# Programs of three engines written out lap by lap in a two-layer graph kernel

## Chip, cores and metric

One core of a Trainium2 chip runs the whole program. The metric is the time of one execution on the device in microseconds (us); the number to compare is the median of several runs.

## What is computed

Two relational graph convolutions over 3125 nodes with 128 features, 50000 edges sorted by target node and 4 edge types:

```python
ew = (edge_weight - edge_weight.min()) / (edge_weight.max() - edge_weight.min() + 1e-08)
# conv(x, W, root, bias):
xj = x[src]
m = 0
for r in range(4):
    m = m + (edge_type == r)[:, None] * (xj @ W[r])
m = m * ew[:, None]
out = segment_sum(m, dst, 3125) + x @ root + bias
# the whole:
h = relu(layernorm(x))
h = relu(conv(h, W1, root1, b1))
h = conv(h, W2, root2, b2)
return x + h
```

## The kernel before

Edges are cut into 392 tiles of 128, four tiles to a group, four groups (slots 0 to 3) to a lap. Each of the two layers runs 24 laps (LAPS) and two groups more. Nodes are cut into 25 blocks of 128. The kernel is written engine by engine, each engine with a program of its own, and the engines meet by semaphores only. Within a program the order is that of the text.

- **POOL** issues one indirect DMA per tile (`gather_tile`, L329) that brings the 128 source rows of the tile from HBM into `gathered`. The last tile of slots 1, 2 and 3 is left to PE (from lap 2 on in layer 0, from lap 0 on in layer 1), so a lap has 13 gathers. Each slot's gathers wait for its index (`slot_indexed`).
- **ACT** does for each slot, once PE has summed the slot's previous group: copies the four tiles' source numbers (`place_index`, L392), then builds the four selection matrices with two activations a tile (`build_select`, L407 and L414). Per lap it also copies the source numbers that PE will spread (`place_cols`, L401), a transposed block (`take_cols`) and in layer 0 the finished block (`new_block`).
- **PE** multiplies, per slot, the gathered rows with the selections into `window_ps` (`sum_group`, L766, 8 weight loads a slot). For the tiles that are not gathered by DMA it spreads the source numbers (`spread_sources`, L808, into `other_block_ps`), and multiplies one-hot matrices with the node table (`gather_piece`, L793, two pieces a slot of 13 and 12 blocks, into `edge_ps` for slot 1 and `gather_ps` for slots 2 and 3). Once a lap it multiplies one finished node block (L822 to L848). PE's program is written out over all laps.
- **DVE** adds each window into `sums` at a column that depends on data: `window_cols` (L570) loads a value from `first_nodes` into a register and splits it into two column numbers; `add_window` (L576 to L580) waits and adds. It builds the one-hot matrices (`build_piece`, L593 to L599, six a lap) and joins the two halves of the product (`join_parts`, L606 to L610, three a lap). It also adds x in layer 1 (`result_block`, L624) and makes the remainder part of each new block in layer 0 (`split`, L618).

The order in DVE's lap is: load of a column, join of slot 1, the two adds of slot 0; load, **join of slot 2, one-hot piece 5**, first add of slot 1, **one-hot piece 0 of the next lap, join of slot 3, piece 1**, result or split, second add of slot 1, two loads, pieces 2 and 3, adds of slot 2, first add of slot 3, piece 4, second add. PE's lap is: slot 0, pieces 3 and 4, slot 1, `spread_sources` for the next lap, piece 5, a transpose, slot 2, pieces 0 and 1 of the next lap, slot 3, piece 2, the node block. `spread_sources` overwrites the numbers from which DVE builds one-hots, so it waits until DVE's piece 5 is done:

```python
if not is_static(lap) or lap > MATMUL_FROM[l]:
    pe.wait_ge(onehot_ready[l], piece_number(l, lap, 0))
```

Where the lap is a register (inside `Fori`), semaphore counts such as `(matmul_number(l, lap, s) + 1) * len(HALVES)` and addresses such as `ds(b * F, F)` are worked out by the engine's sequencer in each lap; where it is a Python integer they are constants in the instruction. `is_static(lap)` tells the two apart. In a layer DVE's loop covers laps 3 to 22, ACT's laps 2 to 23, POOL's laps 2 to 23 in layer 0 and 0 to 23 in layer 1; the laps beside these are written out already.

Of the kernel before, what the change touches and what calls it, by code (L numbers as in the profile page):

```python
# [46 lines left out]
LAPS = GROUPS // SLOTS  # L47
# [3 lines left out]
MATMUL_FROM = (2, 0)  # L51
# [5 lines left out]
def gnn_kernel(nc, x_rows, src, dst, window_base, edge_type, edge_weight,  # L57
# [11 lines left out]
    with ctx:  # L69
# [215 lines left out]
        def _(pool):  # L285
# [55 lines left out]
            for l in range(2):  # L341

                if l == 0:
                    pool.wait_ge(rows_stored, 16 * CHUNKS)
                else:
                    pool.wait_ge(regular_finish[0]["stored"], 16 * BLOCKS)
                    with if_irregular(pool):
                        pool.wait_ge(again_finish[0]["stored"], 16 * BLOCKS)
                for lap in range(MATMUL_FROM[l]):
                    for s in range(SLOTS):  # L350
                        gather(l, lap * SLOTS + s, s, lap)
                with pool.Fori(MATMUL_FROM[l], LAPS) as lap:
                    for s in range(SLOTS):
                        gather(l, lap * SLOTS + s, s, lap)
                if l == 0:

                    pool.wait_ge(irregular_ready, 1)
                    nc.gpsimd.partition_all_reduce(irregular_all[:, :], irregular[:, :], P,
                                                   bass.bass_isa.ReduceOp.max).then_inc(irregular_reduced, 1)
                gather(l, GROUPS - 2, 0, LAPS)  # L360

                pool.wait_ge(slot_indexed[l], GROUPS)
                for k in range(LAST_TILES):
                    gather_tile(l, 1, k, last_gathered[l][k])
                with if_irregular(pool):
                    with pool.Fori(0, FULL_TILES) as t:

                        pool.wait_ge(edge_indexed, t + l * FULL_TILES + 1)
                        pool.sem_inc(gathers_begun, 1)
                        nc.gpsimd.indirect_dma_start(  # L370
                            out=gathered[:, 0, 0, :], out_offset=None, in_=rows[l],
                            in_offset=bass.IndirectOffsetOnAxis(ap=edge_index[:, :], axis=0),
                        ).then_inc(edge_gathered, 16)

        @block.scalar
        def _(act):
# [80 lines left out]
            for l in range(2):  # L457
                fin = regular_finish[l]
                if l == 1:
                    place_cols(l, 0)  # L460
                    for s in range(SLOTS):
                        build_select(l, s, s, range(GROUP))
                    place_cols(l, 1)
                for s in range(SLOTS):
                    replace_index(l, SLOTS + s, s)
                with act.Fori(2, LAPS) as lap:
                    b = lap - 2
                    place_cols(l, lap)
                    replace_index(l, lap * SLOTS, 0)
                    replace_index(l, lap * SLOTS + 1, 1)  # L470
                    replace_index(l, lap * SLOTS + 2, 2)
                    take_cols(l, fin, b)
                    replace_index(l, lap * SLOTS + 3, 3)
                    new_block(l, fin, b)
                replace_index(l, GROUPS - 2, 0)
                replace_index(l, GROUPS - 1, 1)
                take_cols(l, fin, LAST - 2)

                act.wait_ge(last_turned, l + 1)
                nc.scalar.copy(last_cols[:, :, :], other_block_ps[:, P:3 * P].rearrange("p (k n) -> p k n", n=P)  # L480
                               ).then_inc(last_cols_taken, 1)
                new_block(l, fin, LAST - 2)
                if l == 0:

                    act.wait_ge(windows_summed[0], GROUPS)
                    for s in range(SLOTS):
                        place_index(1, s, s)
                new_block(l, fin, LAST - 1, other_block_ps)
                new_block(l, fin, LAST, turned_ps)
                if l == 0:  # L490

                    act.wait_ge(fin["multiplied"], BLOCKS)
                    nc.scalar.memzero(sums[:, LAST * BCOLS:]).then_inc(last_sums_cleared, 1)
                with if_irregular(act):
                    fin = again_finish[l]
                    with act.Fori(0, BLOCKS) as b:
                        take_cols(l, fin, b)
                        new_block(l, fin, b)

        @block.vector  # L500
        def _(dve):
# [158 lines left out]
            for l in range(2):  # L660
# [62 lines left out]
                    if l == 0 and is_static(lap) and lap == 1:  # L723
                        edge_regularity()

                lap_of_groups(0)
                lap_of_groups(1)
                lap_of_groups(2)
                with dve.Fori(3, LAPS - 1) as lap:
                    lap_of_groups(lap)  # L730
                lap_of_groups(LAPS - 1)
                ahead = [window_cols(g) for g in (GROUPS - 2, GROUPS - 1)]
                add_windows(l, GROUPS - 2, 0, ahead[0])
                result_block(l, fin, LAST - 2)
# [236 lines left out]
```

## Time and profile before

| what | value |
|---|---|
| time, median of 3 runs | 868.55 us (867.64 to 870.13) |
| profiled execution | 866.76 us, span 865.0 us |
| TensorE matmul busy | 793.3 us, 92% of the span |
| weight loads busy | 762.6 us, 88% |
| DVE busy | 654.0 us, 76% |
| ACT busy | 597.0 us, 69% |
| POOL busy | 624.5 us, 72% |

The span runs from the first to the last instruction of the profiled execution. [...] Sequencer work (registers, branches, semaphore waits, loads of a register) is not busy time of its engine; in rows its engine has a q (DVEq).

### The profile page before, as it was taken

The numbers are of one execution on the slowest core, as the hardware profiler recorded it, in microseconds if no ns is written. First come the engines' busy times: TensorE is split into PE (matmuls) and PEld (weight loads), VectorE is DVE, ScalarE is ACT, GpSimd is POOL, SyncE is SP. The second block draws the span as 40 slices with busy tenths as digits, with TensorE's granted clock in tenths as the row PEclk, the third lists the DMA queues.
The fourth block names the chain that finished last, engine by engine and source line by source line (L and its number), as shares of the span: only waits on it lengthen the run. The fifth ranks groups of instructions, "written<-read, shape, count | busy, mean of one in ns | idle before, by whom it ended". The sixth has DMA issues, their size and how long they took to land.

```text
span 865.0 us, 21391 instructions
## 1 busy us (share of the span) xinstructions
PE 793.3 (92%) x5940; PEld 762.6 (88%) x5940; DVE 654.0 (76%) x938; ACT 597.0 (69%) x1929; POOL 624.5 (72%) x678
## 2 busy tenths in 40 slices
PE   0138999999999999999988999999999999999998
PEld 0137999999999999999988899999999999999997
DVE  5227788788788788778838878878878878877882
ACT  5575677777777777777648677677767767767762
POOL 5577777777777777777736777777777777777773
PEclk9999999999999999999998999999999999999999
DMA  6222222222222222222221222222222222222221
GB/s 174 77 52 68 68 68 70 83 68 67 83 68 67 77 74 67 69 81 68 67 77 47 53 56 61 55 56 58 58 55 59 59 56 58 58 55 59 59 56 43
DMA packets 39005, 57.50 MB, mean 66 GB/s; under 512 B 11764, under 2 KB 25312, under 8 KB 38944
## 3 DMA queue, kind: packets, MB, share of 16 engines
q0 software_dynamic: 20608, 42.25, 18.7%
q1 hardware_dynamic: 17612, 13.48, 4.8%
q8 instruction: 51, 0.84, 0.4%
q10 hardware_dynamic: 724, 0.86, 0.4%
q14 instruction: 10, 0.08, 0.0%
HBM read 45.40 MB, written 4.84 MB: 58 GB/s over the span
## 4 chain that ended last, share of the span: by engine, by line
PE 82%; DVE 7%; issue 4%; POOL 4%; DVEq 1%; DMA 1%; ACT 0%; ACTq 0%; POOLq 0%; SPq 0%
PE gather_ps L793 31%; PE window_ps L766 17%; PE edge_ps L793 13%; PE block_ps L848 10%; DVE source_onehot L599 6%; PE other_block_ps L808 5%; PE block_ps L828 2%; PE block_ps L826 2%; POOL gathered L329 2%; DMA gathered<-rows,slot_index 1%; POOL h_rows L317 1%; PE other_block_ps L848 0%; POOL h_rows L322 0%; PE turned_ps L848 0%; DVE gathered L610 0%
## 5 line engine op out<-in xcount | busy, mean ns | idle before, releaser
L329 POOL DMA_INDIRECT gathered<-rows,slot_index x644 | 609.9, 947 | 213.9 <-issue 198.4
L599 DVE TENSOR_TENSOR source_onehot<-other_block_ps,node_id 128x1664 fp32r<-128x1664 f32 (+1 forms) x276 | 497.7, 1818 | 29.8 <-PE other_block_ps L808 24.3
L414 ACT ACTIVATE select<-select,weight,minus_weight 128x96 f32<-128x96 f32 x782 | 301.7, 456 | 39.1 <-ACT select L407 36.7
L793 PE MATMUL gather_ps<-parts,source_onehot 128*128 128x256 f32 x2300 | 309.6, 289 | 0.1
L793 PEld LDWEIGHTS gather_ps<-parts,source_onehot 128*128 128x128 f32 x2300 | 284.5, 190 | 0.3 <-DVE source_onehot L599 0.3
L766 PE MATMUL window_ps<-select,gathered 128*128 128x96 f32 x1564 | 207.8, 277 | 56.4 <-DMA gathered<-rows,slot_index 51.7
L766 PEld LDWEIGHTS window_ps<-select,gathered 128*128 128x128 f32 x1564 | 196.7, 197 | 58.8 <-issue 58.6
L407 ACT ACTIVATE select<-numbers,key 128x96 f32<-128x96 f32 x782 | 229.3, 364 | 9.4 <-DVE minus_weight L543 9.4
L580 DVE TENSOR_TENSOR sums<-sums,window_ps 128x96 f32 x392 | 98.6, 252 | 117.3 <-PE window_ps L766 86.2
L793 PE MATMUL edge_ps<-parts,source_onehot 128*128 128x256 f32 x1150 | 162.3, 293 | 4.6 <-DVE source_onehot L599 2.2
L793 PEld LDWEIGHTS edge_ps<-parts,source_onehot 128*128 128x128 f32 x1150 | 145.4, 193 | 13.6 <-DVE source_onehot L599 12.6
L392 ACT COPY slot_index<-src_sb 128x4 int32 (+1 forms) x196 | 37.3, 193 | 119.8 <-PE window_ps L766 119.7
L848 PE MATMUL block_ps<-W_sb,sums 128*128 128x128 f32 x368 | 93.3, 397 | 0.0
L848 PEld LDWEIGHTS block_ps<-W_sb,sums 128*128 128x128 f32 x368 | 89.4, 327 | 0.0
L610 DVE TENSOR_REDUCE gathered<-gather_ps 128x128 f32<-128x256 f32 x92 | 38.7, 420 | 32.8 <-PE gather_ps L793 31.2
L808 PE MATMUL other_block_ps<-identity,source_cols 128*128 128x128 f32 x276 | 43.3, 295 | 6.1 <-DVE source_onehot L599 2.7
L808 PEld LDWEIGHTS other_block_ps<-identity,source_cols 128*128 128x128 f32 x276 | 35.7, 196 | 12.0 <-issue 10.1
L401 ACT CAST source_cols<-src_sb 128x3 f32 (+1 forms) x46 | 8.9, 194 | 37.3 <-PE block_ps L848 32.7
L434 ACT ACTIVATE h_rows<-block_ps 128x128 f32 (+1 forms) x23 | 6.4, 277 | 31.2 <-PE block_ps L848 31.2
L828 PE MATMUL block_ps<-root_sb,block_cols 128*128 128x128 f32 x92 | 22.5, 326 | 0.0
L826 PE MATMUL block_ps<-b_sb,ones 1*128 1x128 f32 x92 | 22.2, 321 | 0.0
L610 DVE TENSOR_REDUCE gathered<-edge_ps 128x128 f32<-128x256 f32 x46 | 19.3, 419 | 0.6 <-issue 0.6
(79 smaller groups left out, 160.8 us busy)
## 6 DMA issues: line engine op xcount, KB each, us to landing
gathered<-rows,slot_index POOLq DMA_INDIRECT x644, 2.5
sums<-zeros SPq DMA_DIRECT2D x24, 256.0 KB, 2.8
x_sb<-x_rows SPq DMA_DIRECT2D x5, 320.0 KB, 5.1
rows<-h_rows SPq DMA_DIRECT2D x5, 320.0 KB, 2.9
rows<-h_rows SPq DMA_DIRECT2D x24, 64.0 KB
out_rows<-h_rows SPq DMA_DIRECT2D x24, 64.0 KB
W_sb<-W ACTq DMA_DIRECT2D x2, 256.0 KB
ew_sb<-edge_weight ACTq DMA_DIRECT2D x1, 196.0 KB, 2.8
```

The source lines that it names most:

```text
L329: nc.gpsimd.indirect_dma_start(out=gathered[:, s, k, :], out_offset=None, in_=rows[l], in_offset=bass.IndirectOffsetOnAxis(ap=slot_index[: ...
L407: last = nc.scalar.activation(select[:, s, k, :], numbers[:, 0:COLS], ACT.Abs, bias=key[:, ds(g * GROUP + k, 1)], scale=-1.0)
L414: last = nc.scalar.activation(select[:, s, k, :], select[:, s, k, :], ACT.Relu, bias=weight[:, ds(g * GROUP + k, 1)], scale=minus_weight[: ...
L580: nc.vector.tensor_tensor(sums[:, ds(cols[j], COLS)], sums[:, ds(cols[j], COLS)], window_ps[s % 2][:, j * COLS:(j + 1) * COLS], ALU.add).t ...
L599: nc.vector.tensor_tensor(source_onehot[:, blocks, :], sources_ps[:, None, k * P:(k + 1) * P].to_broadcast([P, count, P]), node_id[:, bloc ...
L610: nc.vector.tensor_reduce(out=gathered[:, s, GROUP - 1, :], in_=gather_ps[MATMUL_SLOTS.index(s)][:, 0:PARTS * F].rearrange("p (q f) -> p f ...
L766: return nc.tensor.matmul(window_ps[s % 2][:, j * COLS:(j + 1) * COLS], gathered[:, s, k, :], select[:, s, k, :], start=(k % PAIR == 0), s ...
L793: last = nc.tensor.matmul(gather_ps[q // len(HALVES)][:, 0:PARTS * F], source_onehot[:, b, :], parts[l][:, b, :, :].rearrange("p q f -> p ...
L808: last = nc.tensor.matmul(sources_ps[:, k * P:(k + 1) * P], source_cols[:, k:k + 1].to_broadcast([P, P]), identity[:, :], start=True, stop ...
L826: nc.tensor.matmul(product[:, 0:F], ones[:, :], b_sb[l][:, :], start=True, stop=False)
L828: nc.tensor.matmul(product[:, 0:F], block_cols[:, :], root_sb[l][:, :], start=False, stop=False).then_inc(fin["rooted"], 1)
L848: last = nc.tensor.matmul(product[:, 0:F], block_sums[:, r, :], W_sb[l][:, r * F:(r + 1) * F], start=False, stop=(r == R - 1))
```

## The change

Three loops become Python loops, so their bodies are emitted once a lap with constants: POOL's gathers, ACT's lap and DVE's lap, in both layers. PE's and SyncE's programs stay. The order of work in every engine stays. `window_cols` still loads its value at run time; only the address it loads from becomes a constant.

```diff
@@ gpsimd
-                with pool.Fori(MATMUL_FROM[l], LAPS) as lap:
+                for lap in range(MATMUL_FROM[l], LAPS):
                     for s in range(SLOTS):
                         gather(l, lap * SLOTS + s, s, lap)
@@ scalar
-                with act.Fori(2, LAPS) as lap:
+                for lap in range(2, LAPS):
                     b = lap - 2
                     place_cols(l, lap)
@@ vector
-                lap_of_groups(0)
-                lap_of_groups(1)
-                lap_of_groups(2)
-                with dve.Fori(3, LAPS - 1) as lap:
+                for lap in range(LAPS):
                     lap_of_groups(lap)
-                lap_of_groups(LAPS - 1)
```

## Rows read from the trace of the kernel before

**Rows 1.** The page: the span, busy time, and the chain that ended last.

```profile
span 865.0 us, 21391 instructions
...
PE 793.3 (92%) x5940; PEld 762.6 (88%) x5940; DVE 654.0 (76%) x938; ACT 597.0 (69%) x1929; POOL 624.5 (72%) x678
...
PE 82%; DVE 7%; issue 4%; POOL 4%; DVEq 1%; DMA 1%; ACT 0%; ACTq 0%; POOLq 0%; SPq 0%
```

**Rows 2.** Waits, 100 to 430 us (layer 0): who waited, us, times, longest.

```profile
PEld edge_ps L793 <- DVE source_onehot L599: 5.5, 20, 0.3
...
PEld other_block_ps L808 <- issue: 3.5, 20, 0.2
```

**Rows 3.** Waits, 495 to 840 us (layer 1).

```profile
PEld edge_ps L793 <- DVE source_onehot L599: 4.4, 21, 0.3
PEld other_block_ps L808 <- issue: 3.7, 20, 0.2
```

**Rows 4.** Single laps: length, busy us of PE, PEld, DVE, ACT, POOL, clock, DMA.

```profile
300.28:316.86 16.58, 16.46 (x129) 15.87 (x128) 13.54 (x18) 12.18 (x41) 12.26 (x13) 1.00 0.26 72
496.46:512.87 16.41, 16.36 (x129) 15.89 (x127) 13.53 (x18) 11.64 (x39) 12.45 (x14) 1.00 0.23 59
529.38:545.91 16.53, 16.48 (x129) 15.88 (x127) 13.53 (x18) 11.63 (x39) 12.39 (x14) 1.00 0.22 57
```

**Rows 5.** Timeline, weight loads after slot 0, layer 1: laps 3 and 23.

```profile
512.87 3.06 PEld L793 LDWEIGHTS gather_ps<-parts,source_onehot 128*128 128x128 f32 x25
...
843.23 3.06 PEld L793 LDWEIGHTS gather_ps<-parts,source_onehot 128*128 128x128 f32 x25
```

**Rows 6.** Timeline, DVE: the join of slot 2, layer 1, laps 2 and 4.

```profile
498.21 0.42 DVE L610 TENSOR_REDUCE gathered<-gather_ps 128x128 f32<-128x256 f32 x1 [0.60 <-PE gather_ps L793]
...
531.33 0.42 DVE L610 TENSOR_REDUCE gathered<-gather_ps 128x128 f32<-128x256 f32 x1 [0.68 <-PE gather_ps L793]
```

**Rows 7.** DVE's sequencer before that join: lap 4 (530.3 to 531.35), last row lap 2.

```profile
L570 DVEq FUSED_REGOPS  x2: 60/125/190, 530.4 to 530.9; - x2
...
L606 DVEq FUSED_REGOPS  x1: 60/60/60, 531.1 to 531.1; - x1
...
L609 DVEq ALU_OP  x1: 40/40/40, 531.2 to 531.2; - x1
...
L609 DVEq EVENT_SEMAPHORE  x1: 21/21/21, 498.0 to 498.0; - x1
```

**Rows 8.** Timelines: loads of L808 and the one-hot (q 0) after them.

```profile
304.42 0.74 PEld L808 LDWEIGHTS other_block_ps<-identity,source_cols 128*128 128x128 f32 x6 [0.17 <-issue]
...
305.46 1.89 DVE L599 TENSOR_TENSOR source_onehot<-other_block_ps,node_id 128x1664 fp32r<-128x1664 f32 x1 [0.50 <-PE other_block_ps L808]
...
500.42 0.74 PEld L808 LDWEIGHTS other_block_ps<-identity,source_cols 128*128 128x128 f32 x6
...
501.46 1.89 DVE L599 TENSOR_TENSOR source_onehot<-other_block_ps,node_id 128x1664 fp32r<-128x1664 f32 x1 [0.41 <-PE other_block_ps L808]
...
533.54 0.74 PEld L808 LDWEIGHTS other_block_ps<-identity,source_cols 128*128 128x128 f32 x6 [0.18 <-issue]
...
534.51 1.89 DVE L599 TENSOR_TENSOR source_onehot<-other_block_ps,node_id 128x1664 fp32r<-128x1664 f32 x1 [0.43 <-PE other_block_ps L808]
```

**Rows 9.** POOL's gathers and loop setup by line; a PE wait at 478.69.

```profile
L329 POOL DMA_INDIRECT gathered<-rows,slot_index x273: 940/944/961, 499.8 to 839.4; - x137
...
L352 POOLq FUSED_REGOPS  x1: 50/50/50, 455.2 to 455.2; - x1
...
478.69 0.97 PEld L766 LDWEIGHTS window_ps<-select,gathered 128*128 128x128 f32 x8 [1.70 <-issue]
```

**Rows 10.** DMA queues of instructions: 100 to 440 us, then 60 to 100 us.

```profile
q8 instruction: 20, 0.33, 0.4%
...
q14 instruction: 2, 0.02, 0.1%
```

**Rows 11.** Granted clock at the start of layer 1 (columns as rows 4).

```profile
452.00:463.00 11.00, 8.51 (x48) 7.91 (x49) 7.96 (x6) 10.34 (x33) 5.35 (x6) 0.69 0.16 48
```

## Prediction

> **What bounds the kernel now.** I read the page's totals and its chain first, then the waits of the two long regular stretches, then single laps. TensorE (PE) is busy 92% of the span and the chain that ended last is 82% PE and 7% DVE [rows 1]. So time is to be had only where PE stands still. Within the laps that PE repeats (24 in each layer, some 16.5 us each), the waits list has just two stalls of its weight loads [rows 2, 3]: one before the broadcast of source numbers (L808) and one before the second piece of the one-hot product of slot 3 (L793, `edge_ps`). In layer 0 they are 3.5/20 = 0.175 us and 5.5/20 = 0.275 us per lap; in layer 1 3.7/20 = 0.185 us and 4.4/21 = 0.21 us. Both end with DVE: L808 is put down to "issue", but in the code PE waits there (in spread_sources) for the last one-hot piece, q 5, which DVE starts right after join_parts of slot 2.
>
> ACT and POOL are not on that path in a steady lap: no PE row of rows 2 and 3 names them. So the ACT and POOL halves of the diff can only give what lies beside PE's work, with one exception below.
>
> **A static lap stands in the trace already.** DVE's laps 0, 1, 2 and 23 are written out before the change too; its loop runs over laps 3 to 22. Layer 1's lap 2 has every operation of a looped lap, and the first weight load after its slot-0 window comes at 496.46, that of lap 3 at 512.87: 16.41 us [rows 4]. The looped lap beside it takes 16.53 us with the same 15.88 us of weight loads [rows 4]; the mean of the 20 looped laps is (843.23 - 512.87)/20 = 16.518 us [rows 5]. Difference: 0.108 us a lap.
>
> Where it comes from: in the static lap the join at L610 starts 498.21 - 496.46 = 1.75 us after the lap's first load of the gather product; in the looped one 531.33 - 529.38 = 1.95 us [rows 4, 6]. Between the sum before it and that join DVE's sequencer works in line: the looped form has register steps that the static one has not, 60 ns (of L570's two register steps the other, 190 ns, splits the loaded value and stays), 60 ns at L606 and 40 ns at L609, 160 ns in sum plus their gaps, against one 21 ns semaphore wait [rows 7]. The one-hot piece that follows is 0.20 us earlier, so the stall before L808 goes: it is absent at 500.42 and 0.18 us at 533.54 [rows 8].
>
> **What takes part of it back.** After L808 DVE builds the next one-hot, q 0. From the first load of L808 to its start: 1.04 us in the static lap (501.46 - 500.42), 0.97 us in the looped lap of layer 1 (534.51 - 533.54), 1.04 us in layer 0's loop (305.46 - 304.42) [rows 8]. So 0.07 us is lost in layer 1 when the program becomes static, and nothing in layer 0, whose looped form is already the slower one here (why the two forms differ is not settled by these rows; I take the static number for both). After that PE waits for DVE at `edge_ps` as before, since two one-hots and a join, which stay as they are, stand in between.
>
> **The change part by part.**
> DVE, layer 1: 20 laps x (16.518 - 16.41) = 2.2 us.
> DVE, layer 0: 20 laps x 0.175 us (the stall before L808 goes, the start of q 0 after it stays at 1.04 us) = 3.5 us; a lap of 16.58 [rows 4] becomes 16.41, the same as the static lap of layer 1, which it should be as DVE and PE do the same work in both. Bounds: 0.108 us a lap if layer 0 behaves as layer 1 (2.2 us), 0.25 us a lap if the q 0 start gets the quicker form too (5.0 us). I take 3.5.
> ACT: its register steps and its branch at the lap's end vanish. PE names ACT in no steady wait of rows 2 and 3. Cost and gain nothing; the cover is the next lap's slots, which ACT fills a lap ahead. Bounded at zero from both sides, unless its code arrives late (below).
> POOL: gathers go out back to back, (839.4 - 499.8)/272 = 1.249 us apart [rows 9], 13 a lap, 16.24 us. That is under the lap before (16.52) and under the lap after (16.41), so POOL does not become the bound, but only by 0.17 us a lap. The exception: at the start of layer 1 PE does stand for POOL. At 478.69 it waits 1.70 us before the slot-0 window of lap 1 [rows 9]; the row names no releaser, and I read it as the landing of the slot's gathers, which POOL has issued one after another since the layer's start. There POOL's loop setup, 50 ns and a move [rows 9], goes from the front of the layer. I count 0.1 us.
> The addresses of `sums` stay in registers, since they come from a value loaded out of `first_nodes`; those steps (190 ns each) do not go and are in the static lap that I measure from.
> Sum: 2.2 + 3.5 + 0.1 = 5.8 us.
>
> **Code that has to be fetched.** A loop runs from instructions already on the engine; written out, DVE's, ACT's and POOL's laps must be brought in. For that the nearest rows are these. PE's program is written out in both kernels: its queue brought 20 packets of 16 KB in the 340 us from 100 to 440, and rows 2 show no PE stall that is not DVE's. Queue 14 brought 2 packets of 8 KB between 60 and 100 us, over the static DVE laps [rows 10]. The static lap 2 of layer 1 shows the full gain, so fetching cost nothing there. I take zero; the upper bound is in the second rival. [...]
>
> **The rivals.**
> 1. Nothing measurable. PE keeps its lap because another wait ends just as late once DVE's goes. The candidates are POOL, whose cover shrinks from 0.28 to 0.17 us a lap, and PE's own order. If POOL's cadence or landing takes over, the lap stays at 16.5 and the time within 2.6 us of before: about 868. For it: the thin cover, and the 1.70 us wait at 478.69. Against: static lap 2 ran at 16.41 right after, when POOL was tightest.
> 2. Slower: fetches on DVE, ACT or POOL are not hidden when all three stream at once. Price: PE's lap has 129 loads and 129 matmuls [rows 4] and its queue brings one packet of 16 KB a lap, so 8 KB hold about 130 instructions. DVE's static lap has some 45 (18 on the engine [rows 4], the others counted in its sequencer's records), which makes 40 x 45/130 = 14 fetches on DVE, by a like count some 17 on ACT and 6 on POOL. A stall of the length of a transfer, say 1 us each, on DVE is 14 us less 5.8: 877 us. It decides from 0.4 us a fetch on DVE. Against: rows 10 over static laps.
> 3. More than forecast: the 0.07 us goes as well in both layers, or the `edge_ps` stall of 0.21 to 0.28 us [rows 2, 3] shrinks: 860 us or below.
> 4. The change does not do what it says: waits and register steps stay as they are because the `sums` addresses keep registers alive. The static lap speaks against it; the time would be that before. It goes with rival 1.
>
> **How the numbers follow.** The profiled execution took 866.76 us (span 865.0 [rows 1]) and lies 1.8 us below the median of the runs, 868.55; the sum gives 866.76 - 5.8 = 860.96 for a profiled run like it, and 862.75, say 862.9, for the median. [...] Bounds: 5.8 + 1.5 (rival 3) + 1.7 gives 859.5; only layer 1's 2.2 us, with 1.7 us of clock against it, gives 868.0. Chances: forecast 0.70, rivals 1 and 4 together 0.15, rival 2 0.10, rival 3 0.05. The range 859.5 to 868.0 leaves out rival 2, the far part of 3 and a little of 1. A change under 0.3% (2.6 us) can't be told from none. Faster by more than that: 0.75 (the forecast and rival 3); within it: 0.15 (rivals 1 and 4); slower: 0.10 (rival 2).
>
> **What would show it.** Right: laps of 16.41 us in both layers; the L808 stall gone in laps 3 to 22 while the one at `edge_ps` keeps its 0.21 to 0.28 us; the join 1.75 us after the lap's first load; queue 14 with some 35 packets more and no DVE gap beside them. Wrong: L808 stalls that stay, gaps of DVE, ACT or POOL that end with "issue" at even steps of a few laps, PE waits on the landing of gathers in the middle of a layer.

## The result, and the profile after

The changed kernel takes 863.15 us (median of 6 runs, 862.86 to 865.01) against 867.95 us for the kernel before in the same series (6 runs, 866.43 to 870.13): a ratio of 0.994, 95% interval 0.9919 to 0.9962, or 4.8 us less. Forecast were 862.9 us and a gain of 5.8 us. The two times lie closer together than the two gains because the kernel before came out 0.6 us lower in this series than the 868.55 us from which the forecast was counted down. The profiled executions are 863.47 us (after) and 866.76 us (before), 3.3 us apart. The kernel after has four lines fewer above PE's program, so L804, L789, L762 and L844 are the former L808, L793, L766 and L848.

The page of the kernel after, against [rows 1]; the line of q14 is its DMA queue of instructions other than PE's (packets, MB, share), the last line the chain that ended last:

```profile
span 861.7 us, 18074 instructions
...
PE 788.4 (91%) x5940; PEld 763.1 (89%) x5940; DVE 654.0 (76%) x937; ACT 593.7 (69%) x1929; POOL 624.8 (73%) x678
...
q14 instruction: 43, 0.35, 0.1%
...
PE 66%; issue 12%; DVE 9%; POOL 7%; DVEq 2%; DMA 2%; ACT 0%; POOLq 0%; SPq 0%; ACTq 0%
```

Some 3300 register and branch instructions are gone (21391 before). In the kernel before, L606, whose count is `(matmul_number(l, lap, s) + 1) * len(HALVES)`, has 120 register steps of DVE's sequencer of 60 ns (median), three in each of the 40 looped laps. L624, with `ds(b * F, F)`, has 20 of 86 ns, one in each looped lap of layer 1, and L401 has 44 of 72 ns on ACT, one in each looped lap. In the kernel after none of the three lines has a register step. Busy time didn't hold them: DVE's is 654.0 us with these steps and without. The work of the engines is the same; PE's 5 us less of matmul time are no work saved, since the count is the same and the weight loads (PEld) stay at 763 us. POOL's share of the chain has grown from 4% to 7% here and DMA's from 1% to 2%, but a second profiled execution of the same kernel (`c_after_again`, the control below) has 3% and 1%, so these shares don't show what the forecast missed; the end of PE's timeline does.

The waits of the two regular stretches, layer 0 (100 to 430 us) first, then layer 1 (491 to 835 us): who waited for whom, us in all, times, longest. They answer to [rows 2, 3]:

```profile
PEld edge_ps L789 <- DVE source_onehot L599: 5.5, 20, 0.3
PEld other_block_ps L804 <- issue: 0.2, 1, 0.2
```

```profile
PEld edge_ps L789 <- DVE source_onehot L599: 5.4, 20, 0.3
PEld other_block_ps L804 <- issue: 0.4, 2, 0.2
```

The stall before `spread_sources` is gone from nearly all laps (3.5 and 3.7 us before, 20 times each), and the one at `edge_ps` is 0.27 us in both layers: as before in layer 0 (5.5/20), up from 0.21 us (4.4/21) in layer 1. That is the part which the forecast expected to be taken back in layer 1. Now a lap and its join, against [rows 4, 6]. First two single laps of layer 1 (length, busy us of PE, PEld, DVE, ACT, POOL, clock, DMA), then from the timelines the first load of the first of them and its `spread_sources` load, and the join of slot 2:

```profile
526.46:542.87 16.41, 16.34 (x129) 15.88 (x128) 13.53 (x18) 11.59 (x38) 12.45 (x14) 1.00 0.23 60
542.87:559.46 16.59, 16.44 (x129) 15.85 (x127) 13.53 (x18) 11.59 (x38) 12.61 (x14) 1.00 0.22 57
```

```profile
526.49 3.06 PEld L789 LDWEIGHTS gather_ps<-parts,source_onehot 128*128 128x128 f32 x25
...
530.45 0.74 PEld L804 LDWEIGHTS other_block_ps<-identity,source_cols 128*128 128x128 f32 x6
```

```profile
528.24 0.42 DVE L610 TENSOR_REDUCE gathered<-gather_ps 128x128 f32<-128x256 f32 x1 [0.60 <-PE gather_ps L789]
```

The join starts 528.24 - 526.49 = 1.75 us after the lap's first load, as forecast (looped 1.95). From that load to the next lap's (542.87) it is 16.38 us; the window above begins 0.03 us early. The lap after it is one of the three that are longer. Counted from one `spread_sources` load to the next, the regular laps of both layers are 16.39 us (in layer 1 from its sixth such load on), except three of 16.6 us (171.94 to 188.54, 530.45 to 547.04, 710.99 to 727.59).

**The account of the two profiled executions** follows from the first and the last `spread_sources` load of the stretches. Before, they start at 105.56 and 420.44 us in layer 0 and the last one of layer 1 at 830.87 us; the span ends at 865.0. After:

```profile
106.36 0.74 PEld L804 LDWEIGHTS other_block_ps<-identity,source_cols 128*128 128x128 f32 x6
...
418.01 0.74 PEld L804 LDWEIGHTS other_block_ps<-identity,source_cols 128*128 128x128 f32 x6
...
825.95 0.74 PEld L804 LDWEIGHTS other_block_ps<-identity,source_cols 128*128 128x128 f32 x6
```

| stretch | before, us | after, us | difference |
|---|---|---|---|
| start to first load | 105.56 | 106.36 | +0.8 |
| 19 laps of layer 0 | 314.88 | 311.65 | -3.2 |
| change of layer, laps of layer 1 | 410.43 | 407.94 | -2.5 |
| last load to end | 34.1 | 35.8 | +1.6 |
| span | 865.0 | 861.7 | -3.3 |

The start has nothing to do with the change: the control has that load at 104.85 us, and over all kernels of this study it lies between 104.1 and 107.3. The end is another matter. PE's last windows, before (first fence) and after (second), from the timelines of PE:

```profile
855.12 1.70 PE L766 MATMUL window_ps<-select,gathered 128*128 128x96 f32 x14
857.12 2.13 PE L848 MATMUL other_block_ps<-W_sb,sums 128*128 128x128 f32 x8 [0.30 <-DVE sums L580]
```

```profile
851.90 0.46 PE L762 MATMUL window_ps<-select,gathered 128*128 128x96 f32 x2 [0.41 <-DMA gathered<-rows,slot_index]
853.47 0.46 PE L762 MATMUL window_ps<-select,gathered 128*128 128x96 f32 x2 [1.10 <-DMA gathered<-rows,slot_index]
```

After the change PE stands 0.41 + 1.10 = 1.5 us for the last two gathers; before, none. The reason is in POOL's gathers of layer 1, by line (count, shortest/mean/longest ns, first to last), before and after:

```profile
L329 POOL DMA_INDIRECT gathered<-rows,slot_index x319: 940/944/961, 456.1 to 853.1; - x160
```

```profile
L329 POOL DMA_INDIRECT gathered<-rows,slot_index x319: 940/944/962, 453.6 to 850.7; - x160
```

The row is 397.0 us long in both kernels, 318 intervals of 1.249 us: POOL never pauses in layer 1, whether PE's lap takes 16.52 or 16.39 us. It begins late (the wait of [rows 9] at 478.69 us is there after the change too, at 476.19), gains on PE by 0.15 to 0.28 us a lap, and has to give that back at the end, where the last two groups, of four and three tiles, leave no tile to PE: seven gathers in a row are 8.7 us, and PE gets through them sooner. What counts is therefore how long after POOL's last gather the span ends: 865.0 - 853.1 = 11.9 us before, 861.7 - 850.7 = 11.0 us after, where PE waits for that very gather. So before the change POOL had 0.9 us to spare over the whole layer (1.0 and 1.2 us in `e2_act_pool_only` and `e5_dve_layer0` below, which loop DVE in layer 1 too). From the first gather of the layer to the end it is 408.9 us before and 408.1 after: of the 2.5 us in the table's row of layer 1, 0.8 us reach the end. That 0.8 is of one pair; with the other executions of either kind (409.3 us twice with DVE looped, 408.1 to 408.4 written out) it lies between 0.5 and 1.2.

### The profile page after: what moved, and what is told of

Same layout as the page of the kernel before. It is cut to its first block, busy times and chain, and to the rows that moved or that the text cites. A ratio compares the mean times of both kernels' runs of the same rounds, so it can differ in the third digit from the quotient of the medians.

```text
span 861.7 us, 18074 instructions
## 1 busy us (share of the span) xinstructions
PE 788.4 (91%) x5940; PEld 763.1 (89%) x5940; DVE 654.0 (76%) x937; ACT 593.7 (69%) x1929; POOL 624.8 (73%) x678
## 4 chain that ended last, share of the span: by engine, by line
PE 66%; issue 12%; DVE 9%; POOL 7%; DVEq 2%; DMA 2%; ACT 0%; POOLq 0%; SPq 0%; ACTq 0%
PE gather_ps L789 24%; PE window_ps L762 15%; PE edge_ps L789 9%; PE block_ps L844 9%; DVE source_onehot L599 8%; POOL gathered L329 6%; PE other_block_ps L804 4%; PE block_ps L824 2%; PE block_ps L822 2%; DVEq L570 1%; DMA gathered<-rows,slot_index 1%; DVE gathered L610 1%; DMA rows<-h_rows 1%; POOL h_rows L317 1%; DVEq L580 1%
## 5 line engine op out<-in xcount | busy, mean ns | idle before, releaser
L414 ACT ACTIVATE select<-select,weight,minus_weight 128x96 f32<-128x96 f32 x782 | 301.7, 456 | 24.0 <-ACT select L407 0.8
L789 PE MATMUL gather_ps<-parts,source_onehot 128*128 128x256 f32 x2300 | 309.4, 289 | 0.0
L789 PEld LDWEIGHTS gather_ps<-parts,source_onehot 128*128 128x128 f32 x2300 | 284.3, 190 | 0.0
L762 PE MATMUL window_ps<-select,gathered 128*128 128x96 f32 x1564 | 208.2, 278 | 57.7 <-DMA gathered<-rows,slot_index 52.7
L762 PEld LDWEIGHTS window_ps<-select,gathered 128*128 128x128 f32 x1564 | 197.1, 197 | 60.2 <-issue 53.0
L407 ACT ACTIVATE select<-numbers,key 128x96 f32<-128x96 f32 x782 | 228.6, 363 | 8.8 <-DVE minus_weight L543 8.8
L789 PE MATMUL edge_ps<-parts,source_onehot 128*128 128x256 f32 x1150 | 163.9, 295 | 6.7 <-DVE source_onehot L599 2.2
L789 PEld LDWEIGHTS edge_ps<-parts,source_onehot 128*128 128x128 f32 x1150 | 147.1, 195 | 15.3 <-DVE source_onehot L599 13.5
L392 ACT COPY slot_index<-src_sb 128x4 int32<-128x4 int32 x196 | 37.2, 193 | 142.2 <-PE window_ps L762 140.2
L844 PE MATMUL block_ps<-W_sb,sums 128*128 128x128 f32 x368 | 93.3, 397 | 0.0
L844 PEld LDWEIGHTS block_ps<-W_sb,sums 128*128 128x128 f32 x368 | 89.4, 327 | 0.0
L804 PE MATMUL other_block_ps<-identity,source_cols 128*128 128x128 f32 x276 | 42.3, 290 | 4.7 <-DVE source_onehot L599 2.8
L804 PEld LDWEIGHTS other_block_ps<-identity,source_cols 128*128 128x128 f32 x276 | 34.9, 192 | 5.6 <-issue 3.7
L434 ACT ACTIVATE h_rows<-block_ps 128x128 f32<-128x128 f32 x23 | 6.4, 278 | 33.0 <-PE block_ps L844 33.0
L401 ACT CAST source_cols<-src_sb 128x3 f32<-128x3 int32 x46 | 8.8, 192 | 28.4 <-PE block_ps L844 28.2
```

The lines of the kernel that those rows point to most:

```text
L407: last = nc.scalar.activation(select[:, s, k, :], numbers[:, 0:COLS], ACT.Abs, bias=key[:, ds(g * GROUP + k, 1)], scale=-1.0)
L414: last = nc.scalar.activation(select[:, s, k, :], select[:, s, k, :], ACT.Relu, bias=weight[:, ds(g * GROUP + k, 1)], scale=minus_weight[: ...
L762: return nc.tensor.matmul(window_ps[s % 2][:, j * COLS:(j + 1) * COLS], gathered[:, s, k, :], select[:, s, k, :], start=(k % PAIR == 0), s ...
L789: last = nc.tensor.matmul(gather_ps[q // len(HALVES)][:, 0:PARTS * F], source_onehot[:, b, :], parts[l][:, b, :, :].rearrange("p q f -> p ...
L804: last = nc.tensor.matmul(sources_ps[:, k * P:(k + 1) * P], source_cols[:, k:k + 1].to_broadcast([P, P]), identity[:, :], start=True, stop ...
L844: last = nc.tensor.matmul(product[:, 0:F], block_sums[:, r, :], W_sb[l][:, r * F:(r + 1) * F], start=False, stop=(r == R - 1))
```

## The experiments

The theory: DVE's register steps before the join of slot 2 delayed the one-hot for which PE waits before `spread_sources`; nothing else in the diff matters; and in layer 1 a part of what the laps gain is given back at the end, to POOL. The rivals: ACT or POOL written out brings the gain or a part; it is the number of instructions, not where they stand; layer 1's gain reaches the end whole. Each kernel is compared with the kernel before, timed beside it on the same chip. Its medians were 866.59 us beside `e1`, `e2`, `e3` and `e10`, 867.68 beside `e4`, `e7`, `e8` and `e9`, and 867.73 beside `e5`, `e6`, `e11` and the control.

### Which engine brings it

`e1_dve_only` writes out only DVE's laps, `e2_act_pool_only` only ACT's and POOL's.

```diff
# e1_dve_only, against before
-                lap_of_groups(0)
-                lap_of_groups(1)
-                lap_of_groups(2)
-                with dve.Fori(3, LAPS - 1) as lap:
+                for lap in range(LAPS):
                     lap_of_groups(lap)
-                lap_of_groups(LAPS - 1)
```

> DVE's laps written out, ACT and POOL keep their loops. Theory (the gain is DVE's sequencer steps ahead of the join of slot 2): the whole gain of the change, 863 us, laps of 16.39 us in both layers, the stall before the broadcast of source numbers gone. Rival (ACT's and POOL's shorter programs give a part): less than 3 us gained, 865 us or more.

Measured: 862.68 us, ratio 0.9947 (0.9930 to 0.9964). Laps of 16.39 us, the same three longer ones, and the same end, PE's last windows:

```profile
850.85 0.46 PE L762 MATMUL window_ps<-select,gathered 128*128 128x96 f32 x2 [0.74 <-DMA gathered<-rows,slot_index]
852.35 0.46 PE L762 MATMUL window_ps<-select,gathered 128*128 128x96 f32 x2 [1.04 <-DMA gathered<-rows,slot_index]
```

```diff
# e2_act_pool_only, against before
-                with pool.Fori(MATMUL_FROM[l], LAPS) as lap:
+                for lap in range(MATMUL_FROM[l], LAPS):
...
-                with act.Fori(2, LAPS) as lap:
+                for lap in range(2, LAPS):
```

> ACT's and POOL's laps written out, DVE keeps its loop. Theory: nothing gained, 868 us, laps of 16.57 us in layer 0 and 16.52 us in layer 1, the stall of 0.17 to 0.18 us before the broadcast in every lap. Rival: 2 us or more gained.

Measured: 866.36 us, ratio 1.0000 (0.9987 to 1.0013). Laps of 16.57 and 16.51 us, as before; its waits in layer 0 (100 to 430 us) are those of [rows 2]:

```profile
PEld edge_ps L793 <- DVE source_onehot L599: 5.5, 20, 0.3
PEld other_block_ps L808 <- issue: 3.4, 20, 0.2
```

So the whole gain is DVE's. ACT and POOL written out are worth nothing that can be measured, though ACT's gap between its two activations (L407 to L414) shrinks from 0.21 to 0.12 us each time: PE waits for the selections in no steady lap.

### Number of instructions or their place

`e3_loop_load_later` keeps all loops and all register steps of the kernel before. It moves one line: the load of the columns for slot 1 goes behind the join and the one-hot, out of the path to L808.

```diff
# e3_loop_load_later, against before
-                    cols = window_cols(g + 1)
                     join(lap, 2)
                     piece(lap, 5)
+                    cols = window_cols(g + 1)
                     add_window(l, g + 1, 1, 0, cols)
```

> The kernel before, all loops kept, but DVE's load of the column of slot 1 stands behind the join of slot 2 and the one-hot piece after it, in place of ahead of them. Theory: some 0.6 us of sequencer work leaves the way to the join, so the join starts 1.75 us after the first load of the gather product as in the program written out, and laps shrink to 16.34 to 16.42 us: 863 us with no change of the loops. Rival (loops cost by their branches, their back edges or their register waits in general): 867 to 868 us, laps as before.

Measured: 862.67 us, ratio 0.9950 (0.9935 to 0.9964). Loops, no additional instruction, and the time of `e1_dve_only` (862.68) in the same series, as far as six runs with a spread of 2 to 3.5 us can tell. The L808 stall is gone from both layers. The lap's first load (PEld) and the join after it:

```profile
525.02 3.06 PEld L793 LDWEIGHTS gather_ps<-parts,source_onehot 128*128 128x128 f32 x25
```

```profile
526.86 0.42 DVE L610 TENSOR_REDUCE gathered<-gather_ps 128x128 f32<-128x256 f32 x1 [0.57 <-PE gather_ps L793]
```

The join starts 1.84 us after the load, halfway between 1.95 and 1.75, and the stall is gone at that already. Expected was 1.75. What was moved away is, in the lap of [rows 7], 60 + 190 ns of register steps and the load between them:

```profile
L570 DVEq TENSOR_LOAD <-first_nodes x1: 304/304/304, 530.5 to 530.5; - x1
```

Of these 554 ns only 0.11 us come out at the join. Most of them had passed while the join had to wait for PE's product anyway, as the row above still has it do.

Laps are 16.48 us in layer 0 and 16.40 in layer 1, against 16.39 for both when written out. Layer 0 keeps 0.09 us of its looped form; why is not settled. Over its 19 laps this kernel takes 1.5 us longer than `e1_dve_only` (313.13 against 311.59 us between the same loads), which the profiled pair makes up by 1.0 us before these laps and 0.9 us between the layers, neither of them a matter of the edit as far as the rows show. So in layer 0 the moved load brings about half of what writing out brings, and the equal medians don't rule out a difference of that size. The end is the same as well, 0.73 + 1.06 us of waits for the last gathers. So the stall comes from the place: what stood between PE's product and DVE's join. Writing the laps out was one way to shorten that, moving the load another.

`e7_second_load` turns it round: the changed kernel with that load twice ahead of the join.

```diff
# e7_second_load, against after
                     cols = window_cols(g + 1)
+                    cols = window_cols(g + 1)
                     join(lap, 2)
```

> The kernel after, with DVE's load of the column of slot 1 and its split made twice ahead of the join of slot 2: 0.5 to 0.6 us more sequencer work at that place, no more work of the engine. Theory: every lap grows by nearly all of it, some 0.45 us, as the join, the one-hot and PE's broadcast follow in a chain: 46 laps, 20 us, 883 us. Rival (the sequencer's work is hidden by the engine's): no change, 863 us.

Measured (4 runs): 890.62 us, ratio 1.0263 (1.0243 to 1.0284), 27.5 us more than the changed kernel where some 20 were expected. The join starts 2.25 us after the lap's first load instead of 1.75, and nearly the whole of that comes out at L805, the L804 of the others (layer 1, one lap; then the waits of layer 0):

```profile
550.08 0.74 PEld L805 LDWEIGHTS other_block_ps<-identity,source_cols 128*128 128x128 f32 x6 [0.48 <-issue]
```

```profile
PEld other_block_ps L805 <- issue: 14.2, 19, 1.1
PEld edge_ps L790 <- DVE source_onehot L599: 5.3, 19, 0.3
```

In layer 1 a lap grows by 0.47 us (16.39 to 16.86), nearly the 0.50 us by which the join is later. In layer 0 it grows by 0.73 us (16.39 to 17.12), the stall being 14.2/19 = 0.75 us. The direction and the place are shown; the 0.26 us more in layer 0 are what the expectation missed, and their cause is open.

### One layer at a time

`e5_dve_layer0` writes DVE's laps out in layer 0 only, `e6_dve_layer1` in layer 1 only; ACT and POOL as in the changed kernel.

```diff
# e5_dve_layer0, against after (e6_dve_layer1 has l == 1)
-                for lap in range(LAPS):
-                    lap_of_groups(lap)
+                lap_of_groups(0)
+                lap_of_groups(1)
+                lap_of_groups(2)
+                if l == 0:
+                    for lap in range(3, LAPS - 1):
+                        lap_of_groups(lap)
+                else:
+                    with dve.Fori(3, LAPS - 1) as lap:
+                        lap_of_groups(lap)
+                lap_of_groups(LAPS - 1)
```

> The kernel after, with DVE's laps 3 to 22 as a loop again in layer 1; written out in layer 0 alone. Theory: laps of 16.39 us in layer 0 and 16.52 us in layer 1, no wait of PE for gathers at the end; it gains layer 0's 20 x 0.18 = 3.6 us less what fetches cost. Against the kernel after it loses 2.5 us in layer 1's laps and gets back 1.5 us at the end: 864 to 864.5 us.

Measured: 863.64 us, ratio 0.9952 (0.9938 to 0.9966), or 4.1 us less. Laps of 16.39 and 16.51 us.

> The same with DVE written out in layer 1 alone. Theory: laps of 16.57 us in layer 0 and 16.39 us in layer 1, and since POOL issues without a pause in layer 1, PE waits 1.5 us for gathers at the end: the gain of the laps, 20 x 0.125 = 2.5 us, comes to 1.0 us, 867 us where before is 868. Rival (the terms of the two layers are as forecast and both reach the end): 2.2 us or more gained.

Measured: 866.52 us, ratio 0.9983 (0.9968 to 0.9997), or 1.2 us less. Laps of 16.57 and 16.39 us. The rows of POOL's gathers of layer 1, `e5_dve_layer0` first, then `e6_dve_layer1`:

```profile
L329 POOL DMA_INDIRECT gathered<-rows,slot_index x319: 940/944/957, 452.3 to 849.4; - x160
```

```profile
L329 POOL DMA_INDIRECT gathered<-rows,slot_index x319: 940/944/961, 456.3 to 853.4; - x160
```

The spans end at 861.6 and 864.7 us. Layer 0 written out lets POOL begin 3.8 us sooner than before (456.1), and the span ends 3.4 us sooner: from the first gather to the end it is 409.3 us, and 12.2 us from the last one, so POOL has its time to spare as before. Layer 1 written out doesn't move POOL's beginning; its regular laps gain some 2.2 us, but from the first gather the end comes after 408.4 us instead of 408.9, and 11.3 us after the last one. No wait for a gather shows at this end, as PE was slow there: between 852 and 857 us the granted clock is 0.51 of full, where it is 1.00 before, and its matmuls into `window_ps` take 417 ns each there, where they take 273 ns before (columns as for the laps):

```profile
852.00:857.00 5.00, 5.00 (x22) 4.55 (x22) 0.71 (x3) 0.00 (x0) 1.88 (x2) 0.51 0.16 41
```

PE then reached the last windows late by itself, and even so ended only 0.2 to 0.3 us above the 11.0 us at which POOL would have stopped it. So this execution lost its gain to the clock, and it doesn't show POOL's limit itself. The 1.2 us between the medians has an interval of 0.3 to 2.8 us, in which the 0.8 us from POOL's row lie and the 2.2 us of the laps do too; this kernel alone doesn't tell them apart. That POOL stops PE is shown by the waits in the other kernels, which all end 11.0 to 11.1 us after the last gather (the changed kernel, the control, `e1`, `e3`, `e4` and `e8`), and by the next experiment. Written out in layer 0 alone, DVE gives 4.1 of the control's 4.5 us.

### POOL as the end of layer 1

`e10_two_gathers_fewer` takes two gathers away from POOL in the middle of layer 1 (of two tiles in slot 0 of lap 12; their place in `gathered` keeps older rows, so two tiles are summed from wrong rows). Nothing else is faster by it; if PE's wait at the end is POOL's unbroken row of gathers, it goes.

```diff
# e10_two_gathers_fewer, against after
-                for k in range(GROUP - by_matmul(l, lap, s)):
+                for k in range(2 if (l, lap, s) == (1, 12, 0) else GROUP - by_matmul(l, lap, s)):
...
-                    pe.wait_ge(rows_gathered[l][s], 16 * GROUP * (turn + 1))
+                    pe.wait_ge(rows_gathered[l][s], 16 * (GROUP * (turn + 1) - 2 * (l == 1 and s == 0 and turn >= 12)))
```

> The kernel after, with two of the gathers of slot 0 left out in lap 12 of layer 1 (the rows of the lap before are summed in their place). Theory (in layer 1 POOL issues without a pause and so sets the end): POOL is 2.5 us ahead from there on, the waits of PE for gathers at the very end, 0.4 and 1.1 us, vanish: 1.5 us less than the kernel after, 861.6 us. Rival (those waits are the landing time of late indices, not POOL's pace): 863.2 us, waits stay.

Measured: 861.46 us, ratio 0.9944 (0.9926 to 0.9962); in the same series `e1_dve_only` has 862.68. POOL's gathers from 450 us on, and PE at the end:

```profile
L329 POOL DMA_INDIRECT gathered<-rows,slot_index x317: 940/945/962, 451.5 to 846.3; - x159
```

```profile
849.26 1.70 PE L762 MATMUL window_ps<-select,gathered 128*128 128x96 f32 x14
851.26 2.13 PE L844 MATMUL other_block_ps<-W_sb,sums 128*128 128x128 f32 x8 [0.30 <-DVE sums L580]
```

The row is 394.8 us long, 316 x 1.249, again without a pause, 2.5 us shorter for the two gathers removed from its middle. PE's waits at the end are gone; the span ends 12.9 us after the last gather, and 34.3 us after the last `spread_sources` load (824.92), as before the change (34.1) and not 35.8 as after it. From the first gather it is 407.7 us, only 0.4 less than after the change. This execution lost time at the other end of the layer: one of its first laps took 17.07 us where the changed kernel's took 15.29, with a granted clock of 0.83 between 475 and 485 us (1.00 in the changed kernel). In time it is 1.2 us between the medians; the intervals of the two ratios overlap, so the rows carry this and the time only agrees.

`e4_pool_starts_sooner` approaches the same thing from the front. At the change of layer POOL waits for the stored rows and only then loads its flag for irregular edges and branches on it; here flag and branch go first.

```diff
# e4_pool_starts_sooner, against after
-                    pool.wait_ge(regular_finish[0]["stored"], 16 * BLOCKS)
                     with if_irregular(pool):
                         pool.wait_ge(again_finish[0]["stored"], 16 * BLOCKS)
+                    pool.wait_ge(regular_finish[0]["stored"], 16 * BLOCKS)
```

> The kernel after, but at the start of layer 1 POOL reads the flag and branches while it still has to wait for the stored rows, in place of after that wait. Theory (POOL issues the 319 gathers of layer 1 without a pause and its start sets the end): some 0.6 us of POOL's sequencer leaves the way, the first gather comes 0.5 to 0.7 us sooner after the last store, and the time falls by as much, to 862.5 us. Rival (PE and DVE set layer 1): as the kernel after, 863.1 us.

Measured: 862.59 us, ratio 0.9939 (0.9923 to 0.9954). After the rows of layer 0 have landed (seen at SyncE, whose program passes the same wait) the first gather follows in 0.9 us instead of 1.6. This kernel first, then the kernel after:

```profile
450.88 0.94 POOL L329 DMA_INDIRECT gathered<-rows,slot_index  x1 [12.48 <-DMA rows<-h_rows]
```

```profile
453.61 0.94 POOL L329 DMA_INDIRECT gathered<-rows,slot_index  x1 [13.33 <-issue]
```

SyncE's wait ended at 450.0 and at 452.0 us. POOL's row starts 0.7 us sooner relative to the landing. From the last gather (847.9) to the end of the span (859.0) it is again 11.1 us. The median is 0.6 us under that of the changed kernel, about the 0.7 us that POOL's row is sooner, but the spread of the runs (1 to 2 us) doesn't let one call it a gain. Alone it is inconclusive.

### Is POOL's share the limit for more?

The other stall, `edge_ps`, is 0.27 us a lap. `e8_join_later` puts the join of slot 3 behind the one-hot piece for which PE waits there.

```diff
# e8_join_later, against after
-                    join(lap, 3)
                     piece(lap + 1, 1)
+                    join(lap, 3)
```

> The kernel after, with DVE's join of slot 3 behind the one-hot piece 1 of the next lap in place of ahead of it, so that PE's remaining stall of 0.28 us a lap at the product into edge_ps goes. Theory (PE and DVE set layer 0, POOL's pace sets layer 1): laps of layer 0 fall from 16.39 us to about 16.15 us, some 4 us in all; layer 1 gains nothing, since PE then waits for gathers as much as it gained: 859.5 us. Rival (POOL is not the bound of layer 1): both layers gain, 856 us or below.

Measured: 861.44 us, ratio 0.9941 (0.9920 to 0.9962), where 859.5 us was expected. Laps are 16.23 us in both layers (one of 17.02 in layer 1, with a wait of 0.8 us for ACT's selections) and the `edge_ps` stall is gone. A lap of layer 0 (columns as above), and PE's waits for gathers from 470 us on:

```profile
302.00:318.23 16.23, 16.23 (x128) 15.87 (x128) 13.53 (x19) 12.06 (x41) 12.28 (x13) 1.00 0.24 74
```

```profile
PE window_ps L762 <- DMA gathered<-rows,slot_index: 5.6, 4, 2.1
```

PE is busy in all of the 16.23 us by the profile: within such a lap nothing is left to win without less work for PE. In layer 1 a lap gains 0.16 us over the changed kernel, up to 3.2 us in 20 laps, and none of it arrives: three of the four waits (2.14, 0.64 and 1.15 us) stand at the layer's end, and the span ends 11.1 us after the last gather, as in the changed kernel. Layer 0's laps gain 3.1 us in the profiled executions; 1.8 us is seen between the medians of this kernel and the control, and the rest is not accounted for.

`e9_join_and_start` has the edits of `e8_join_later` and `e4_pool_starts_sooner` together.

> Both edits together, the earlier branch of POOL and the later join. Theory: the gains add, since one is in layer 0 and one in layer 1: 859 us.

Measured: 861.56 us, ratio 0.9924 (0.9908 to 0.9939), where 859 us was expected. Its profiled execution spends 33.9 us between the last `spread_sources` of layer 0 and the first of layer 1, two more than the changed kernel's, with a granted clock of 0.76 of full there:

```profile
428.00:463.00 35.00, 30.95 (x182) 29.59 (x182) 16.04 (x25) 20.44 (x69) 16.16 (x19) 0.76 0.19 60
```

The changed kernel has 0.90 in the same stretch. One execution doesn't tell whether the edit brings this or the moment does, so the miss of the expected 859 us has no shown cause, and what the two edits are worth together stays open here.

`e11_loops_all_edits` is the kernel before, all loops kept, with the three moves of `e3_loop_load_later`, `e8_join_later` and `e4_pool_starts_sooner`.

> All loops kept as before, with three moves in the text: DVE's load behind the join of slot 2, DVE's join of slot 3 behind piece 1, POOL's branch ahead of its wait for the rows. Theory: what writing out gave comes from order alone, so this is as fast as the same edits on the kernel written out, 861.5 us. Rival (the kernel written out keeps an advantage): 863 us or more.

Measured: 861.00 us (859.85 to 861.3), ratio 0.9913 (0.9893 to 0.9933). No stall of a weight load is left in layer 0. From its page:

```profile
span 859.3 us, 21390 instructions
...
q14 instruction: 10, 0.08, 0.0%
```

```profile
PE window_ps L766 <- DMA gathered<-rows,slot_index: 2.8, 2, 2.6
```

Three lines moved and none written out give 6.7 us, 2.2 us more than the changed kernel in the same series (`c_after_again`). Its fair partner is `e9_join_and_start`, the kernel written out with the last two of these moves: 861.56 us, ratio 0.9924 (0.9908 to 0.9939). The ratios overlap, so the written-out form shows no advantage in the time, though laps of layer 0 are again 0.09 us longer in the looped form (16.32 against 16.23 us).

`c_after_again` is the changed kernel once more, as a control beside the last three.

> The kernel after, unchanged, as the measure for the runs beside it: 4.8 us less than before, as first measured.

Measured: 863.23 us, ratio 0.9941 (0.9921 to 0.9962), 4.5 us less than before.

## Why the prediction was right, and where it was off

**The bound.** Right. The two stalls of the weight loads were the only ones in a regular lap, and the one charged to "issue" was DVE's one-hot, as read from the code: moved alone (`e3_loop_load_later`) or loaded further (`e7_second_load`), DVE's work before the join makes that stall vanish or grow. Taking the static lap of layer 1 from the trace as the measure of what a written-out lap costs held to 0.02 us.

**DVE's terms.** Right in size. Layer 1's laps were forecast to gain 2.2 us, read from the first load of lap 3 to that of lap 23 (330.36 us). After the change the same stretch is 838.36 - 510.08 = 328.28 us, 2.1 us less:

```profile
510.08 3.06 PEld L789 LDWEIGHTS gather_ps<-parts,source_onehot 128*128 128x128 f32 x25
...
838.36 3.06 PEld L789 LDWEIGHTS gather_ps<-parts,source_onehot 128*128 128x128 f32 x25
```

A regular lap gains a little more than forecast, 0.125 us, and the two longer laps take 0.4 us back. The other 0.4 us of the 2.5 in the table lie before lap 3, where two executions of the changed kernel differ by as much (92.07 us from the last load of layer 0 to the first of lap 3, 91.72 in the control, 92.43 before). Layer 0's 3.5 us stand against 3.2 us in the account, whose 19 laps gain 0.18 us each, 3.4 us, less 0.2 for the one longer lap, and against 4.1 us in `e5_dve_layer0`. That the 0.175 us stall would go whole in layer 0 was right, and so was the reason why layer 1 gains less: there `edge_ps` takes 0.06 us back.

**ACT and POOL at nothing.** Right, ratio 1.0000 (`e2_act_pool_only`). The 0.1 us counted for POOL's loop setup can't be seen in it.

**"POOL does not become the bound, but only by 0.17 us a lap".** This step failed. POOL's 16.24 us were compared with PE's 16.41, lap by lap, and on that scale POOL has time to spare. But POOL doesn't stop when it is ahead in layer 1; its 319 gathers stand in one row without a pause, and what has to be compared is the whole row, 397 us, with PE's whole layer. The layer's two ends, where POOL begins late and where all tiles are POOL's, had used up all but some 0.9 us of the margin before the change. So the end waits for POOL, 1.5 us in the profiled execution (1.1 to 1.8 in `c_after_again`, `e1_dve_only`, `e3_loop_load_later`), and of what layer 1's laps gain 0.8 us reach the end of the span. With 0.8 in the place of 2.2 the forecast is 3.5 + 0.8 = 4.3 us, beside 4.8 us in the first series, 4.5 in the control's and 3.9 in `e1_dve_only`'s (866.59 - 862.68). The error stayed small because layer 0 carries the larger term, and the median came within 0.3 us of the forecast only with the help of the lower median before: by gains it is 4.8 us against 5.8. The same limit is why layer 1 gave nothing more in `e8_join_later`.

The first rival had named POOL, with the place wrong: its cadence or landing takes over within the laps, and the lap stays at 16.5. It happens once, at the end.

**Fetches at nothing.** Near enough. The queue of instructions brings 43 packets after and 10 before, 33 more where 35 were forecast; DVE alone brings 14 more (`e1_dve_only`: 24), as worked out, ACT and POOL 19 (`e2_act_pool_only`: 29) where 23 were. No lap but three shows a cost. In the lap from 542.87 the sum that normally stands 0.71 us for PE stands 1.03, and the load of that lap is late:

```profile
526.93 0.25 DVE L580 TENSOR_TENSOR sums<-sums,window_ps 128x96 f32 x1 [0.71 <-PE window_ps L762]
...
543.66 0.25 DVE L580 TENSOR_TENSOR sums<-sums,window_ps 128x96 f32 x1 [1.03 <-PE window_ps L762]
```

```profile
547.04 0.74 PEld L804 LDWEIGHTS other_block_ps<-identity,source_cols 128*128 128x128 f32 x6 [0.20 <-issue]
```

A packet of the instruction queue comes at 544.3 us, inside that lap (so does another at 536.9 us, in the lap before). The same three laps are long in `e1_dve_only`, in `e10_two_gathers_fewer` and in the control, and none in the kernel before, `e2_act_pool_only` and `e3_loop_load_later`. Where DVE is written out in layer 1 alone (`e6_dve_layer1`), the one long regular lap is another (795.85 to 812.43 us), and again a packet comes inside it, at some 810.5 us. That ties the long laps to DVE's written-out program, 3 x 0.21 = 0.6 us in all; that the fetch in them is the cause rests on this coincidence in time and was not tried. As for the loops, the queue of instructions that serves DVE, ACT and POOL (q14) brings no packet between 100 and 440 us in the kernel before; five of its ten come before that and five after. So as far as that queue shows the loops ran there from instructions that the engines already had. The other such queue (q8) brings 51 packets in both kernels. What a fetch costs that is not hidden no run shows: the second rival's 1 us was an estimate, beside the 0.4% x 16 x 340/20 = 1.1 us that a packet of 16 KB took in [rows 10]. `e3_loop_load_later` branches back in every lap, and in layer 1 its laps are 16.40 us against 16.39 written out.

**The range** of 859.5 to 868.0 us held. No run shows the 1.7 us for the clock that are in both its ends. What they show is a granted clock of 0.69 of full from 452 to 463 us before [rows 11] and of 0.69 in the same window in the changed kernel, and in `e6_dve_layer1` the matmuls of 417 ns at 0.51 where 273 ns are taken at 1.00. What held as well was the reading that the sum has to be set against the profiled execution's own time: the profiled pair is 3.3 us apart and the medians 4.8, and 0.8 us of that difference is the start of one of the two, late by itself.

## What to carry to other kernels

Ask what an engine's sequencer does between the event it waits for and the instruction that others wait for. In this kernel a register load and its arithmetic cost nothing that shows in layer 1 behind that instruction (16.40 against 16.39 us a lap). Before it they cost what was not covered by a wait for the event: 0.2 us of sequencer steps made the stall, and one more load with its split, when nothing was covered any longer, cost 0.47 us a lap. Moving the load two statements down brought the same median, within some 1.5 us, as writing 40 laps out. And compare an engine that never idles with the others over the whole stage, ends included, not per lap: a margin that is positive in each lap can be used up at the ends, and then what is gained elsewhere in the stage is partly or wholly given back in a wait at its end.

## What the runs showed of the hardware that was not expected

DVE is busy 76% of the span, and still some 0.2 us of its sequencer's work set PE's pace in every lap. One more register load with its split before the join, which makes the join 0.50 us later, costs 0.47 us a lap in layer 1 and 0.73 us in layer 0. A row of 319 gathers takes 397.0 to 397.3 us in every kernel with PE's lap between 16.23 and 16.52 us, whether POOL's program is looped or written out. And with the laps of three engines written out 33 more packets of instructions of 8 KB came, and three laps were 0.2 us longer.
